# Normalised residual and values turned by DMA transposes instead of TensorE transposes and copies

## The edit

The TensorE transposes of both tensors and the copies behind them go. SP issues one DMA transpose per tile, from SBUF to SBUF: 128x512 of `vnst` into `vnT_sb`, and 128x2048 of `xn2` into `xn2T`, the latter behind that round's store and load of the residual. Who waited for the transposes or copies now waits for the DMA. The PSUM tiles `miscb` and `T0b` go; `misc` and `T0f` no longer share their bank. The core of the diff:

```diff
+        def turn_values(t):                                   # SP
+            s.wait_ge(vn_done, t + 1)
+            s.dma_start_transpose(out=four(vnT_sb[:, :])[:, :, tokens(t)], in_=vnst[:, :]).then_inc(vnT_in, 16)
...
         for q in range(NQJ):
             h, part = QJ[q]
+            if q % 2 == 0 and 1 <= q // 2 <= NMY:
+                turn_values(q // 2 - 1)
             s.wait_ge(kh_done, NKJ + q + 1)
...
             s.dma_start(out=x2d[tokens(t), :], in_=x2[t % 2][:, :]).then_inc(x2_st[t % 2], 16)
             if t + 2 < NMY:
                 s.dma_start(out=xr[t % 2][:, :], in_=x_my[tokens(t + 2), :]).then_inc(xr_in[t % 2], 16)
+            s.wait_ge(xn2_done, t + 1)
+            s.dma_start_transpose(out=xn2T[:, :].rearrange("p (c q) -> p c q", c=NCB)[:, :, tokens(t)],
+                                  in_=xn2[t % 2][:, :]).then_inc(xnT_in[t % 2], 16)
...
                 if t >= 1:                                    # VectorE, ahead of vnst
-                    v.wait_ge(vtr_done, t)
+                    v.wait_ge(vnT_in, 16 * t)
...
-            if q % 2 == 1 and 1 <= q // 2 <= NMY:
-                t = q // 2 - 1
-                v.wait_ge(vtr_done, t + 1)
-                v.tensor_copy(four(vnT_sb[:, :])[:, :, tokens(t)], four(miscb[:, 0:512])).then_inc(vnT_done, 1)
...
             v.wait_ge(ysb_done, u + 1)                        # VectorE, product(u)
+            if u == 0:
+                v.wait_ge(vnT_in, 16 * NMY)
...
             if t >= 2:                                        # ScalarE, normal(t)
-                a.wait_ge(tr_done, 2 * (t - 1))
+                a.wait_ge(xnT_in[t % 2], 16 * (t // 2))
...
-        def place_xT(t):
-            for r, T in enumerate((T0b, T1b)):
-                a.wait_ge(tr_done, 2 * t + r + 1)
-                a.activation(xn2T[:, :].rearrange("p (c q) -> p c q", c=NCB)[:, r * 8:(r + 1) * 8, tokens(t)],
-                             T[:, :].rearrange("p (c q) -> p c q", c=8), AF.Copy).then_inc(xnT_done, 1)
...
-                    for j in range(NKV):                      # TensorE, query projection
-                        tr = te.transpose(miscb[:, j * 128:(j + 1) * 128], vnst[:, j * 128:(j + 1) * 128], eye_sb[:, :])
-                    tr.then_inc(vtr_done, 1)
...
-        def turn(t):
-            te.wait_ge(xn2_done, t + 1)
-            for r, T in enumerate((T0b, T1b)):
-                if t >= 1:
-                    te.wait_ge(tok_done if r == 0 else tw_done, t)
-                for j in range(8):
-                    c = r * 8 + j
-                    mm = te.transpose(T[:, j * 128:(j + 1) * 128], xn2[t % 2][:, c * 128:(c + 1) * 128], eye_sb[:, :])
-                mm.then_inc(tr_done, 1)
...
         def router(t):
-            te.wait_ge(xnT_done, 2 * t + 2)
+            te.wait_ge(xnT_in[t % 2], 16 * (t // 2 + 1))
+            if t >= 1:
+                te.wait_ge(tok_done, t)
...
         def turn_factors(t):
             te.wait_ge(tok_done, t + 1)
+            if t >= 1:
+                te.wait_ge(tw_done, t)
...
             wo_part(s, 1, 8, NH)
             if s >= 2:
                 turn_factors(s - 2)
-            if s >= 1:
-                turn(s - 1)
...
             if i == 0:                                        # gate(i)
-                te.wait_ge(xnT_done, NMY)
+                for k in range(2):
+                    te.wait_ge(xnT_in[k], 16 * (NMY // 4))
...
             if i == 3:
-                te.wait_ge(xnT_done, 2 * NMY)
+                for k in range(2):
+                    te.wait_ge(xnT_in[k], 16 * (NMY // 2))
...
             if i == 1:
                 turn_factors(NMY - 2)
-                turn(NMY - 1)
```

More of the change, by code:

```diff
@@ L244, in build @@
     accp = [ps(pA, f"accp{i}", [128, 512], F32) for i in range(5)]
[L245 to L248, removed]
+    misc = ps(pA, "misc", [128, 512], F32)
     ssp = [ps(pA, f"ssp{i}", [128, 512], F32) for i in range(2)]
@@ L256, in build @@
     wop = [ps(pC, f"wop{i}", [128, 1024], F32) for i in range(3)]
[L257 to L260, removed]
+    T0f = ps(pC, "T0f", [128, 512], F32)
     T1b = ps(pC, "T1b", [128, 1024], BF16)
@@ L287, in build @@
     vsq_done, vred_done, vrs_done = sem("vsq_done"), sem("vred_done"), sem("vrs_done")
-    vn_done, vtr_done, vnT_done = sem("vn_done"), sem("vtr_done"), sem("vnT_done")
+    vn_done, vnT_in = sem("vn_done"), sem("vnT_in")
     wq_in = [sem(f"wq_in{i}") for i in range(6)]
@@ L305, in build @@
     x2_st = [sem("x2_st0"), sem("x2_st1")]
-    xn2_done, tr_done, xnT_done = sem("xn2_done"), sem("tr_done"), sem("xnT_done")
+    xn2_done, xnT_in = sem("xn2_done"), [sem("xnT_in0"), sem("xnT_in1")]
     rup_in, vbg_in, vbu_in = sem("rup_in"), sem("vbg_in"), sem("vbu_in")
@@ L537, in gpsimd @@
             if n == 0:
-                g.wait_ge(tr_done, 2 * NMY)
+                for i in range(2):
+                    g.wait_ge(xnT_in[i], 16 * (NMY // 2))
             elif n == 4:
@@ L1145, in normal @@
             if t >= 2:
-                a.wait_ge(tr_done, 2 * (t - 1))
+                a.wait_ge(xnT_in[t % 2], 16 * (t // 2))
             a.activation(xn2[t % 2][:, :], x2[t % 2][:, :], AF.Identity, scale=rC[1][:, :],
                          bias=nmC[1][:, :]).then_inc(xn2_done, 1)
-        def place_xT(t):
-            for r, T in enumerate((T0b, T1b)):
-                a.wait_ge(tr_done, 2 * t + r + 1)
-                a.activation(xn2T[:, :].rearrange("p (c q) -> p c q", c=NCB)[:, r * 8:(r + 1) * 8, tokens(t)],
-                             T[:, :].rearrange("p (c q) -> p c q", c=8), AF.Copy).then_inc(xnT_done, 1)
         for s in range(NMY + 2):
-            if s >= 2:
-                place_xT(s - 2)
             if 1 <= s <= NMY:
@@ L1309, in tensor @@
                                start=(cb == 0), stop=(cb == NCB - 1))
-                if cb == 3 and q % 2 == 0 and 2 <= q // 2 < NMY + 2:
-                    t = q // 2 - 2
-                    te.wait_ge(vn_done, t + 1)
-                    if t >= 1:
-                        te.wait_ge(vnT_done, t)
-                    else:
-                        te.wait_ge(c_in, 32)
-                    for j in range(NKV):
-                        tr = te.transpose(miscb[:, j * 128:(j + 1) * 128], vnst[:, j * 128:(j + 1) * 128], eye_sb[:, :])
-                    tr.then_inc(vtr_done, 1)
             mm.then_inc(kq_done, 1)
```

## What the kernel has to compute

```python
h   = layernorm(x)
q, k, v = rms_norm(h @ Wq.T), rms_norm(h @ Wk.T), h @ Wv.T      # per head
y   = softmax(q @ k.T * 128**-0.5) @ v
vn  = v / max(norm(v), 1e-12)                  # normalised values
y   = y - sum(y * vn, -1) * vn
x   = x + layernorm(y @ Wo.T)                  # residual x2
n   = layernorm(x)                             # normalised residual xn2
w   = top-2 of 8 sigmoid(n @ W_router), scaled to sum 1
g   = n @ W_gate + lora + sum_e w_e * lora_e   # rank 8 each, likewise u
out = (silu(g) * u) @ W_down + lora + sum_e w_e * lora_e
x   = x + layernorm(out)
```

## Baseline

| | |
|---|---|
| median of 3 runs | 2669.79 us |
| the profiled execution's own time; span of its slowest core | 2668.43 us; 2666.9 us |
| busy, share of the span: TensorE matmuls, VectorE, ScalarE | 98%, 55%, 54% |
| window 1600 to 1700 us (output projection): TensorE, VectorE, ScalarE busy | 99.13, 69.25, 46.58 us |
| window 510 to 590 us (query projection mostly): TensorE, VectorE, ScalarE busy | 73.91, 42.00, 45.33 us |
| granted TensorE clock in these two windows | 1.00, 0.98 |

### Profiler output for the unedited kernel

The page is one execution under the profiler, slowest core; times in us unless marked ns, Lnnn a source line. Parts: engine busy times, 40 slices in busy tenths (PEclk is TensorE's granted clock), DMA queues, the critical chain, the costliest instruction groups (busy, mean ns, idle before and its releaser), DMA issues.

```text
span 2666.9 us, 38983 instructions; the slowest of 8 cores (2660.3 to 2666.9 us)
## 1 busy us (share of the span) xinstructions
PE 2614.8 (98%) x12502; PEld 1177.1 (44%) x12502; DVE 1465.9 (55%) x2129; ACT 1446.3 (54%) x1525; POOL 189.0 (7%) x301
## 2 busy tenths in 40 slices
PE   6999999999999999999999999999999999999998
PEld 2444444434444444444433345444444444444443
DVE  4777777657888888888888876500000000000013
ACT  4666666469999999999999954300000000000012
POOL 1000000000000001100000000000000000010000
PEclk9999999999999999999999999999999999999999
DMA  8345434440101011111011123553343433465435
GB/s 143 64 66 83 75 64 80 86 89 2 26 7 32 12 31 31 33 39 31 7 27 21 22 80 127 123 92 67 67 76 64 78 65 69 89 135 83 76 62 205
DMA packets 52180, 175.19 MB, mean 66 GB/s; under 512 B 6072, under 2 KB 15800, under 8 KB 47872
## 3 DMA queue, kind: packets, MB, share of 16 engines
q0 software_dynamic: 35712, 130.71, 28.9%
q1 hardware_dynamic: 16272, 41.99, 4.5%
HBM read 282.40 MB, written 20.97 MB: 114 GB/s over the span
## 4 chain that ended last, share of the span: by engine, by line
PE 92%; ACT 2%; DVE 2%; issue 2%; DMA 1%; POOL 0%; DVEq 0%; ACTq 0%; SPq 0%; POOLq 0%
PE S L1340 17%; PE yps L1357 16%; PE ops L1545 11%; PE gup L1509 11%; PE gup L1495 11%; PE accp L1257 8%; PE accp L1283 8%; PE wop L1430 3%; PE accp L1308 2%; PE yps L1387 2%; ACT P L1117 1%; DMA wk<-wk_h 1%; PE t2p L1521 1%; PE ssp L1223 1%; PE gup L1513 1%
## 5 line engine op out<-in xcount | busy, mean ns | idle before, releaser
L1117 ACT ACTIVATE P<-S 128x1536 bf16<-128x1536 f32 (+1 forms) x704 | 942.9, 1423 | 26.1 <-DVE accs L773 13.1
L773 DVE TENSOR_TENSOR accs<-accs,P 128x1536 f16<-128x1536 f16 (+1 forms) x640 | 590.4, 923 | 79.6 <-ACT P L1117 61.5
L1340 PE MATMUL S<-qth,KT_sb 128*128 128x512 bf16 x2048 | 556.9, 379 | 11.4 <-ACT P L1117 2.8
L1357 PE MATMUL yps<-P,V_sb 128*128 128x512 bf16 x2048 | 557.3, 379 | 0.1
L938 DVE TENSOR_TENSOR hid<-sg,gup 128x512 bf16<-128x512 bf16 x86 | 59.0, 687 | 571.1 <-PE gup L1513 571.1
L1173 ACT ACTIVATE sg<-gup 128x512 bf16<-128x512 f32 x86 | 51.3, 598 | 581.0 <-PE gup L1502 581.0
L1340 PEld LDWEIGHTS S<-qth,KT_sb 128*128 128x128 bf16 x2048 | 179.1, 97 | 302.9 <-issue 167.9
L1495 PE MATMUL gup<-xn2T,wg 128*128 128x512 bf16 x1376 | 311.0, 379 | 1.3 <-DVE hid L938 1.3
L1509 PE MATMUL gup<-xn2T,wu 128*128 128x512 bf16 x1376 | 312.3, 380 | 0.0
L1545 PE MATMUL ops<-wdc,hid 128*128 128x512 bf16 x1376 | 302.4, 379 | 0.0
L1357 PEld LDWEIGHTS yps<-P,V_sb 128*128 128x128 bf16 x2048 | 199.8, 98 | 198.4 <-issue 1.9
(11 more groups left out here) (197 smaller groups left out, 2046.1 us busy)
## 6 DMA issues: line engine op xcount, KB each, us to landing
xt<-xT POOLq DMA_DIRECT2D x62, 512.0 KB, 6.0
wg<-wg_r POOLq DMA_DIRECT2D x43, 512.0 KB, 5.1
wu<-wu_r POOLq DMA_DIRECT2D x43, 512.0 KB, 7.2
wdc<-wd_r POOLq DMA_DIRECT2D x40, 512.0 KB, 6.2
wq<-wq_h POOLq DMA_DIRECT2D x18, 512.0 KB, 7.2
wo<-woT POOLq DMA_DIRECT2D x16, 512.0 KB, 5.9
xr<-x_my SPq DMA_DIRECT2D x8, 1024.0 KB, 6.8
x2d<-x SPq DMA_DIRECT2D x8, 1024.0 KB, 4.7
```

The lines of the kernel that those rows point to most:

```text
L773: v.tensor_tensor(a[:, 0:w], a[:, 0:w], P_sb[n % NP][:, 0:w], ALU.add).then_inc(add_done, 1)
L1117: a.activation(P_sb[n % NP][:, 0:w], S_ps[(n + 1) % 2][:, 0:w], AF.Exp, scale=SCALE, bias=SHIFT).then_inc(e_done, 1)
L1340: mm = te.matmul(S_ps[(n + 1) % 2][:, j * 512:(j + 1) * 512], KT_sb[:, kvh * NT + kt * 128:kvh * NT + (kt + 1) * 128], qth[u % 4][:, :], s ...
L1357: mm = te.matmul(yps[u % 2][:, :], V_sb[:, kvh * NT + kt * 128:kvh * NT + (kt + 1) * 128], P_sb[n % NP][:, j * 512:(j + 1) * 512], start=( ...
```

## Expected

Two close limits were taken to alternate: TensorE's stream and the VectorE and ScalarE chain it waits for. Gains 6 x 0.1 + 1.2, about 2 us, stood against a few rounds growing by up to 1 us: 2674 us, range 2664 to 2704.

## On the chip

Run time went up by 1.4%.

The changed kernel takes 2709.03 us (median of 4 runs, 2702.73 to 2712.82), the kernel before 2669.84 us (median of 4): ratio 1.0143, 95% interval 1.013 to 1.0155. It is slower by 39 us.

The account below looks back on a forecast made before the run.

Parts of the forecast that it names:

- slower by over 0.3%: Whole kernel: the outcome that the change makes it slower by more than 0.3%, given a chance of 0.46.
- no change: Whole kernel: the outcome that the time stays within 0.3% of the kernel before, given a chance of 0.46.
- Of 1.2 us per tile about 0.1 is left: Output projection rounds: removing transposes frees about 1.2 us of TensorE, but factors still wait for `tok`; about 0.1 us gained.
- I estimate 6 to 9 us for 512 KB behind: Output projection: a residual transpose behind a 1024 KB load lands in 6 to 9 us, against about 7 us available.
- Only the last tile ... gives its 1.2 us back.: Output projection, last tile: its transposes come after its wait, so removing them gains the full 1.2 us.
- The strongest way to a loss: Output projection: transposes of 15 us stretch rounds to 20.3 us, losing 4.2 us in each of 7; 2699 us.
- I expect nothing there.: Query projection: TensorE already idles 0.47 us ahead of a sum of squares, more than four transposes cost a head; no gain.

## Afterwards

### Why the prediction was wrong

The prediction was 2674 us with a range of 2664 to 2704, and "slower by over 0.3%" had the same chance as "no change". Measured were 2709.03 us against 2669.84 us. The main cause: the DMA transposes of the last two of eight residual tiles run beside GpSimd's loads (the gate and up weights in three groups, and `udn` of 774 KB). On the slowest core of the profile they land in 21.3 and 26.4 us, where the transposes of the five tiles ahead took 4.3 to 5.9 us, and the two routers that read them make TensorE wait 15.07 and 18.32 us. With only the second and third groups and `udn` held back until those transposes had landed the kernel took 2680.7 to 2686.7 us; with one more load moved onto an earlier tile's transpose it took 2736.15 us, and that tile's router waited 7.5 to 27.67 us on the eight cores.

- *"Of 1.2 us per tile about 0.1 is left"*, since TensorE waits for VectorE's routing weights in each round. Right in its mechanism. TensorE and the chain of VectorE and ScalarE were both near 16.2 us a round (the forecast read 16.09 us from rows of weight loads; the matmuls behind them, at 1675.94 and 1692.18, lie 16.24 us apart). With 1.2 us taken out TensorE waits 0.98 to 1.29 us for the routing weights, and five rounds take 16.33 us each instead of 16.25, so nothing was left. A busy share of 99% hid a second limit right behind the first.
- *"I estimate 6 to 9 us for 512 KB behind"* a load on the same queue, with rounds that grow by up to 1 us. This is the step that failed. For the middle rounds it was too high, which did no harm: there the transpose took 4.3 to 5.9 us on the slowest core and no router waited. But the estimate was used for all eight tiles, though the last two have other traffic: GpSimd's weights begin at 1687.92 us, and `udn` waited for the very event that lets the last transpose go. There the transpose took 18.0 to 37.5 us for the last tile but one and 7.9 to 29.6 us for the last on the eight cores. The timeline before has the issue of those weights, at 1684.63 and 1693.04 us; the forecast didn't count them as neighbours of a transpose. The first tile was left out too: its router waited 1.9 to 4.3 us on the eight cores, though the output projection as a whole took no longer.
- *"Only the last tile ... gives its 1.2 us back."* If it did, that can't be seen beside the loss. What wasn't foreseen is the second wait: the late router of the last tile but one holds ScalarE's exponential until 1717.18 us, and the normalising of the last tile stands behind that in ScalarE's program, so that the last transpose goes out only at 1720.34 us.
- *The strongest way to a loss*, 2699 us by transposes of 15 us in every round. That its size came within 10 us of the measured time was luck: the rounds didn't stretch, two waits at the end of the stage did it.
- *In the query projection, "I expect nothing there."* Right as to the gain, but a cost was left out. `vnst` is a single buffer, so the next tile's values wait for the transpose to land; VectorE waited 2.6 to 8.9 us for that on the eight cores, and attention began 6.4 us later in the mean. What this costs in the kernel's time wasn't resolved: with the loads held and the values put back on TensorE the kernel took 2676.4 to 2681.0 us, against 2680.7 to 2686.7 us with the loads held alone, and the intervals overlap.

A wait costs a little more than itself. TensorE had been idle for 15 us before the first of the two late routers; during that router the granted clock was 0.50, the lower level of 1.2 GHz. The router took 2.19 us instead of 1.22, and the 16 matmuls of the up projection behind it 4.13 us instead of 3.62.

The Trainium skill ("Advanced Engine Details and Errata", section X-Bar Transpose (TRN2)) says that transposing DMAs on this chip are as fast as plain ones, and expects 350 to 400 GB/s. This case's trace doesn't agree: by itself, from SBUF to SBUF, a transpose moved some 215 GB/s, while the residual's load just ahead of it, from HBM, moved 273 to 601 GB/s.

What stays open is why the two slow each other, and why not always: on four of the eight cores the last tile's transpose landed in 7.9 to 9.5 us with `udn` beside it. There the third group of weights had landed or landed within 3 us, on the four slow cores they were landing for 4 to 9 us more. But with `udn` held back the transpose took 7.8 us on a core where those weights were landing for 5 us more, and the single load moved beside an earlier tile slowed the transpose on all eight cores. What decides it, and whether it matters that these loads turn f32 into bf16, was not tried. Open in part are also the 14 us that remained with the loads held back.

### What to carry to other kernels

Price a DMA by the traffic of the stretch in which it runs, tile by tile: the last tiles of a stage often meet the next stage's prefetch, and an engine that works in order can turn one late transfer into two waits. Before moving work off a busy engine, work out the second limit from one round's rows; here the engine was 99% busy, and with 1.2 us removed a round took 16.33 us instead of 16.25. If a transpose by DMA is wanted, keep bulk loads of another queue away from it: holding back three groups of loads gave back about 25 of 39 us here.

### What the runs showed of the hardware

- A transpose by DMA and a load of GpSimd's queue (which turns f32 into bf16 on the way) can slow each other far beyond sharing: with one load of 774 KB moved beside it a transpose of 512 KB landed in 13.5 to 33.7 us on the eight cores and the load in 12.8 to 32.7 us, where they took 5.1 to 5.6 us and 6.9 to 8.6 us apart. It isn't so each time: the last tile's transpose landed in 7.9 to 9.5 us beside `udn`, a load of the same size, on four cores. The Trainium skill ("DMA: Bandwidth & Descriptors", section Rules for kernel authors) says that a transpose beside ordinary DMAs needs nothing. That stands in a rule on transposes that damage each other's output and says nothing of the time, for which these runs show that the neighbour matters.
- SP's issue of the transpose itself grows: 1.85 to 3.06 us in middle rounds, 5.81 and 11.03 us beside loads on the slowest core. SP's next orders wait as well: on core 0 one issue took 18.72 us, and the store behind it went out at 1714.89 us, right after it.
- The cores don't fare alike. In the changed kernel one core of each pair (0 and 1, 2 and 3, 4 and 5, 6 and 7) issued the transpose of the last tile but one 2.8 to 5.0 us before the other by its own trace; the earlier one landed in 18.0 to 21.3 us, the later in 31.4 to 37.5 us. The four earlier cores are also the four earliest of all eight, and with `udn` held back the order didn't hold: there the earlier core of two pairs landed in 25.2 and 35.4 us, the later in 23.8 and 32.6 us. So that a pair of cores hinder each other is not shown.
